# Gathering rows once per block of edges, and finding them in a ring through tables

## What was changed

Each of the 782 blocks is gathered once (98 steps of 8, 784 rows in a pass), in all five passes, into a ring of 48 slots. An item finds its block by a register that holds its slot: tables made in the edge stage give each item's slot, the number of gather steps that must have landed for a step of items, and the number of items that must be done before a gather step may write over its slots. A gather step is reported as landed by GpSimd, after it has issued four gathers of the next one. VectorE multiplies one item to an instruction, and the pick on ScalarE takes 16 copies of 4 columns in the place of one.

```
+BSTEPS = -(-KT // (2 * HALF)) * 2        # 98
+RB = 6 * HALF                            # 48 slots

+def gather_blocks(pool, net, table, slots, index, gathered, indexed, go, landed, freed):
+    def row(s, j):
+        pool.indirect_dma_start(slots[:, s * HALF + j, :], None, table,
+                                bass.IndirectOffsetOnAxis(ap=index[:, s, j:j + 1], axis=0)).then_inc(gathered[s], 16)
+    def step(q, s, turn, first=False):
+        if not first:
+            pool.wait_ge(freed, pool.value_load(net.free_of[0:1, bass.ds(q, 1)], min_val=1, max_val=NIP))
+            pool.sem_inc(go, 1)
+        pool.wait_ge(indexed, q + 1)
+        pool.sem_inc(go, 1)
+        for j in range(HALF // 2):
+            row(s, j)
+        if not (first and s == 0):
+            pool.wait_ge(gathered[(s - 1) % 6], (turn if s else turn - 1) * P + P)
+            pool.sem_inc(landed, 1)
+        for j in range(HALF // 2, HALF):
+            row(s, j)
...
 # gcn_pass, TensorE
                 def sum_up(q, s, turn, fresh=False):
-                    pe.wait_ge(gathered[s], turn * P + P)
+                    pe.load(slot, net.slot_of[0:1, bass.ds(q * HALF, HALF)])
+                    pe.wait_ge(landed, pe.value_load(net.need_of[0:1, bass.ds(q, 1)], min_val=1, max_val=BSTEPS))
+                    pe.sem_inc(reached, 1)
...
-                        pe.matmul(sums[j % 4][:, 0:width], onehot[:, s, j, :], rows[:, s, j, :],
+                        at = pe.snap(slot[j], min_val=0, max_val=RB - 1) * width
+                        pe.matmul(sums[j % 4][:, 0:width], onehot[:, s, j, :], flat_rows[:, bass.ds(at, width)],
...
 # gat_pass, VectorE
-                def multiply(b, s, m):
-                    pair, in_half = slice(2 * m, 2 * m + 2), slice(2 * m % HALF, 2 * m % HALF + 2)
-                    half = msg[:, (2 * s + m // 4) % RING, in_half, 0:D]
-                    dve.tensor_tensor(half.rearrange("p j (h f) -> p j h f", f=HID),
-                                      rows[:, s, pair, 0:D].rearrange("p j (h f) -> p j h f", f=HID),
-                                      over(weight[:, pair, :], HID), ALU.mult).then_inc(ready, 1)
+                def multiply(b, s, k):
+                    row = flat_rows[:, bass.ds(dve.snap(slot[k % HALF], min_val=0, max_val=RB - 1) * GW, D)]
+                    out = msg[:, (2 * s + k // HALF) % RING, k % HALF, 0:D]
+                    dve.tensor_tensor(out.rearrange("p (h f) -> p h f", f=HID), row.rearrange("p (h f) -> p h f", f=HID),
+                                      over(weight[:, k, :], HID), ALU.mult).then_inc(ready, 1)
+                def load_slots(b, u):
+                    dve.load(slot, net.slot_of[0:1, bass.ds(b * SUP + u * HALF, HALF)])
...
-                    ch.mark(dve.tensor_tensor(lg[:, 0, 0:SUP, :], rows[:, s, :, D:GW],
+                    ch.mark(dve.tensor_tensor(lg[:, 0, 0:SUP, :], cols[:].rearrange("p h k -> p k h"),
...
 # gat_pass, ScalarE
                 def pick(b, s, turn):
-                    for u in range(2):
-                        act.wait_ge(gathered[2 * s + u], turn * P + P)
-                    act.activation(cols[:].rearrange("p h k -> p k h"), rows[:, s, :, D:GW], ACT.Copy)\
-                        .then_inc(picked, 1)
+                    act.wait_ge(landed, act.value_load(net.need_of[0:1, bass.ds(b * 2 + 1, 1)], min_val=1,
+                                                       max_val=BSTEPS))
+                    act.sem_inc(reached, 1)
+                    for u in range(2):
+                        act.load(slot, net.slot_of[0:1, bass.ds(b * SUP + u * HALF, HALF)])
+                        for j in range(HALF):
+                            at = act.snap(slot[j], min_val=0, max_val=RB - 1) * GW + D
+                            last = act.activation(cols[:, :, u * HALF + j], flat_rows[:, bass.ds(at, HEADS)], ACT.Copy)
+                    last.then_inc(picked, 1)
...
 # prepare_edges: the source column of each block is turned by TensorE; the source in item order is no longer made;
 # the three tables are made with some 16 small VectorE operations
+                ch.link(dve.tensor_copy(need_i[:], k_all[0:1, HALF - 1::HALF]))
...
+                ch.mark(dve.tensor_scalar(net.free_of[:], last_t[:], float(HALF - RB), 1.0, ALU.add, ALU.max))
...
+                ch.link(dve.tensor_copy(net.slot_of[:], slot_f[:]))
```

More of the change, by code:

```diff
@@ L59 @@
 AX = mybir.AxisListType.X
+assert BSTEPS % 6 == 2 and BSTEPS * HALF <= KP and NIP - (NT - 1) <= BSTEPS * HALF and NIP <= 18 * RB
 assert NS * SUP == NIP and NS % RING == 1 and NIP % P == P // 2
@@ L241, in _ @@
                           allow_small_or_imprecise_dtypes=True).then_inc(padded, 1)
-                for t, v in ((src_i, 0), (dst_i, PAD_DST), (prev_i, PAD_DST), (next_i, PAD_DST)):
+                for t, v in ((src_i, 0), (dst_i, PAD_DST), (prev_i, PAD_DST), (next_i, PAD_DST), (last_i, 0)):
                     pool.memset(t[:], v).then_inc(padded, 1)
@@ L260, in _ @@
             def _(sp):
-                sp.wait_ge(padded, 5)
+                sp.wait_ge(padded, 6)
                 n = 0
@@ L294, in _ @@
                 dve.wait_ge(ready, 1)
-                for c in range(2 * KC):
+                for c in range(3 * KC):
                     dve.wait_ge(turned, c + 1)
-                    t = (hi_t, lo_t)[c // KC]
+                    t = (hi_t, lo_t, net.src_col)[c // KC]
                     dve.tensor_copy(t[:, c % KC * P:(c % KC + 1) * P], bank[c % 8][:, 0:P]).then_inc(copied, 1)
-                dve.wait_ge(copied, 2 * KC)
+                dve.wait_ge(copied, 3 * KC)
                 def low_rows(h, col):
@@ L357, in _ @@
                     ch.mark(dve.tensor_copy(ends[:, :, n, :], dst_f[:, :, at:at + 1].broadcast_to([P, KC, HEADS])))
-                ch.link(dve.tensor_copy(item_b[:], item_f[:]))
+                ch.link(dve.tensor_copy(item_b[:], item_f))
                 dve.sem_inc(root, 1)
-                for n in range(6):
+                for n in range(4):
                     what, s = n // 2, n % 2
@@ L375, in _ @@
                 for n, d in enumerate((d0, d127)):
-                    dve.wait_ge(pe_done, 11 + n)
+                    dve.wait_ge(pe_done, 9 + n)
                     for s, cols in enumerate(ITEM_HALVES):
-                        ch.mark(dve.tensor_copy(d[:, cols], bank[6 + s - 6 * n][0:HEADS, 0:cols.stop - cols.start]))
+                        ch.mark(dve.tensor_copy(d[:, cols], bank[6 + s - 2 * n][0:HEADS, 0:cols.stop - cols.start]))
+                ch.link(dve.tensor_scalar(wrap[:], net.part[0:17, 0:1], 1.0, float(RB), ALU.add, ALU.mult))
+                dve.tensor_scalar(past[:], k_all[0:17, :], wrap[:], None, ALU.is_ge).then_inc(root, 1)
                 ch.mark(dve.memset(link[:, 0:1], -BIG))
@@ L390, in _ @@
                 ch.link(dve.tensor_tensor(d0[:], link[:, 0:NIP], whole_run[:], ALU.min))
-                ch.link(dve.tensor_copy(net.pass_back[:], d0[:].rearrange("h (q k) -> h q k", k=SUP)[:, :, ::-1]))
+                ch.mark(dve.tensor_copy(net.pass_back[:], d0[:].rearrange("h (q k) -> h q k", k=SUP)[:, :, ::-1]))
+                ch.link(dve.tensor_copy(need_i[:], k_all[0:1, HALF - 1::HALF]))
+                ch.mark(dve.tensor_scalar(need_i[:], need_i[:], 3, None, ALU.arith_shift_right))
+                ch.link(dve.tensor_scalar(last_i[:], last_i[:], 7, None, ALU.arith_shift_right))
+                ch.mark(dve.tensor_copy(need_f[:], need_i[:]))
+                ch.link(dve.tensor_copy(last_t[:], last_i[:]))
+                ch.mark(dve.tensor_scalar(net.need_of[:], need_f[:], 1.0, None, ALU.add))
+                ch.link(dve.scalar_tensor_tensor(out=last_t[:], in0=iota_i[0:1, 0:BSTEPS], scalar=float(HALF),
+                                                 in1=last_t[:], op0=ALU.mult, op1=ALU.add))
+                ch.mark(dve.tensor_scalar(net.free_of[:], last_t[:], float(HALF - RB), 1.0, ALU.add, ALU.max))
+                dve.wait_ge(ringed, 1)
+                for s in range(2):
+                    ch.link(dve.scalar_tensor_tensor(out=slot_f[:, s * IC:(s + 1) * IC], in0=bank[4 + s][0:1, 0:IC],
+                                                     scalar=-float(RB), in1=k_all[0:1, s * IC:(s + 1) * IC],
+                                                     op0=ALU.mult, op1=ALU.add))
+                ch.link(dve.tensor_copy(net.slot_of[:], slot_f[:]))
             @block.scalar
@@ L425, in _ @@
                 pe.wait_ge(ready, 1)
-                for c in range(2 * KC):
+                for c in range(3 * KC):
                     if c >= 8:
                         pe.wait_ge(copied, c - 7)
-                    pe.transpose(bank[c % 8][:, 0:P], (hi_f, lo_f)[c // KC][:, c % KC, :], net.ident[:])\
+                    pe.transpose(bank[c % 8][:, 0:P], (hi_f, lo_f, src_f)[c // KC][:, c % KC, :], net.ident[:])\
                         .then_inc(turned, 1)
-                pe.wait_ge(padded, 6)
-                pe.wait_ge(copied, 2 * KC)
```

(108 more changed lines are left out.)

30 lines of the change are left out of this document (16 added, 14 removed).

## The computation

```
def gcn_conv(x, src, dst, W, b):
    h = x @ W
    norm = dinv[src] * dinv[dst]
    agg = segment_sum(h[src] * norm[:, None], dst) + h * (dinv * dinv)[:, None]
    return agg + b

def gat_layer(x, src, dst, W, a_s, a_d, b):        # 4 heads of 64
    h = (x @ W).reshape(N, H, F)
    e = leaky_relu(al_s[src] + al_d[dst], 0.2)
    ee = exp(e - segment_max(e, dst)[dst])
    alpha = ee / (segment_sum(ee, dst)[dst] + 1e-16)
    return segment_sum(alpha[:, :, None] * h[src], dst) + b
```

## Baseline

| | |
|---|---|
| time, median of 3 | 7848.49 us (7840.12 to 7849.81) |
| profiled execution | 7848.53 us, span 7845.9 us |
| GpSimd (POOL) busy | 4408.9 us, 56% |
| TensorE (PE) busy | 5030.0 us, 64% |
| VectorE (DVE) busy | 3963.9 us, 51% |
| ScalarE (ACT) busy | 1173.2 us, 15% |

### Its profile

One profiled execution on the slowest core, in us unless ns is written; L12 is line 12 of the kernel. 1 busy time (PEld: TensorE's weight loads), 2 busy tenths in 40 slices (PEclk: granted clock), 3 DMA queues, 4 the chain that ended last, 5 costly groups with the idle time before them and its releaser, 6 DMA issues. The chain is left out here.

```text
span 7845.9 us, 105393 instructions
## 1 busy us (share of the span) xinstructions
PE 5030.0 (64%) x21871; PEld 3584.3 (46%) x21873; DVE 3963.9 (51%) x11254; ACT 1173.2 (15%) x3527; POOL 4408.9 (56%) x4638
## 2 busy tenths in 40 slices
PE   2454554433334896777774778775677774489996
PEld 2444444433333554444443444443444442477875
DVE  9533333211114214777776677777577776811012
ACT  5111111000000221000003000003000002222221
POOL 9277777577774002777771777772677773022221
PEclk9766666555556787777777777777778776599998
DMA  0334343222221003656663565563565664155656
GB/s 9 105 131 133 129 133 120 76 77 80 77 80 38 8 0 126 190 182 191 189 187 104 181 190 185 186 189 96 185 190 184 188 190 141 38 164 172 181 171 198
DMA packets 613008, 1058.18 MB, mean 135 GB/s; under 512 B 195797, under 2 KB 364956, under 8 KB 612764
## 3 DMA queue, kind: packets, MB, share of 16 engines
q1 hardware_dynamic: 422592, 605.82, 23.3%
q0 software_dynamic: 183808, 443.70, 19.9%
q10 hardware_dynamic: 6364, 6.40, 0.2%
HBM read 913.69 MB, written 140.93 MB: 134 GB/s over the span
## 5 line engine op out<-in xcount | busy, mean ns | idle before, releaser
L1493 POOL DMA_INDIRECT x<-gat_rows,gat_pass_index x2496 | 2375.7, 952 | 830.3 <-issue 726.9
L1905 PE MATMUL gat_pass_sum<-gat_pass_msg,gat_pass_onehot 128*128 128x264 f32 x4992 | 2050.5, 534 | 525.3 <-DVE gat_pass_msg L1563 351.6
L535 POOL DMA_INDIRECT gcn_pass_rows<-gcn_rows,gcn_pass_index x1664 | 1574.0, 946 | 651.0 <-issue 457.1
L1905 PEld LDWEIGHTS gat_pass_sum<-gat_pass_msg,gat_pass_onehot 128*128 128x128 f32 x4992 | 1020.6, 241 | 1157.5 <-DVE acc L1552 620.1
L699 PE MATMUL gcn_pass_sum<-gcn_pass_rows,gcn_pass_onehot 128*128 128x128 f32 (+1 forms) x3328 | 767.8, 425 | 1204.4 <-DMA gcn_pass_rows<-gcn_rows,gcn_pass_index 1204.4
L699 PEld LDWEIGHTS gcn_pass_sum<-gcn_pass_rows,gcn_pass_onehot 128*128 128x128 f32 x3328 | 722.2, 329 | 1251.7 <-issue 1138.6
L656 DVE TENSOR_TENSOR acc<-acc,gcn_pass_sum 128x128 f32 (+1 forms) x1664 | 423.5, 255 | 1540.2 <-PE gcn_pass_sum L699 1356.6
L1552 DVE TENSOR_TENSOR acc<-acc,gat_pass_sum 128x264 f32 x2496 | 1049.1, 420 | 185.0 <-issue 123.2
L1563 DVE TENSOR_TENSOR gat_pass_msg<-x,gat_pass_weight 128x512 f32<-128x512 f32 x1248 | 838.9, 672 | 61.9 <-issue 61.7
L2448 DVE TENSOR_SCALAR moe_xe<-moe_x,moe_scale,moe_shift 128x256 f32<-128x256 f32 x112 | 55.7, 539 | 794.9 <-DMA moe_w<-in_L_ffn_W_dram 784.3
L2395 POOL DMA_INDIRECT slot_rows<-moe_y,moe_target x112 | 110.1, 983 | 596.2 <-DVEq L2458 577.4
(11 more groups left out here) (394 smaller groups left out, 5604.0 us busy)
## 6 DMA issues: line engine op xcount, KB each, us to landing
gat_pass_onehot<-hot SPq DMA_DIRECT2D x156, 1024.0 KB
moe_w<-in_L_ffn_W_dram SPq DMA_DIRECT2D x112, 1024.0 KB
gat_pass_hot_t<-hot_t SPq DMA_DIRECT2D x156, 512.0 KB
hot<-gcn_pass_onehot SPq DMA_DIRECT2D x104, 512.0 KB, 3.4
gcn_pass_onehot<-hot SPq DMA_DIRECT2D x104, 512.0 KB
x<-gat_rows,gat_pass_index POOLq DMA_INDIRECT x2496
gcn_pass_rows<-gcn_rows,gcn_pass_index POOLq DMA_INDIRECT x1664
hot_t<-gcn_pass_turned_sb SPq DMA_DIRECT2D x104, 256.0 KB, 2.1
```

Of the source, the lines that this page charges most:

```text
L535: pool.indirect_dma_start(slots[:, h, j, :], None, table, bass.IndirectOffsetOnAxis(ap=index[:, h, j:j + 1], axis=0))\
L1493: pool.indirect_dma_start(rows[:, s // 2, s % 2 * HALF + j, :], None, table, bass.IndirectOffsetOnAxis(ap=index[:, s, j:j + 1], axis=0))\
L1905: pe.matmul(sums[k % 4][:, 0:MW], onehot[:, s, k, :], msg[:, (2 * s + k // HALF) % RING, k % HALF, :], start=True, stop=True).then_inc(sum ...
```

## On the chip

New time over old: 1.0196, so slower.

The changed kernel took 8003.97 us (median of 4, 7972.61 to 8011.08) beside 7844.31 us for the kernel before: a ratio of 1.0196, 95% interval 1.0167 to 1.0224. It is slower by about 2%. The profiled execution took 7972.61 us, its span was 7970.8 us; it is the shortest of the four, so what follows accounts for 125 of the 160 us.

The account below looks back on a forecast made before the run. The prediction took GpSimd's gathers to set the pace in all five passes: 7848 - 300 (fewer gathers) + 20 (GpSimd's load and wait) + 10 (tables) + 45 (ScalarE) = 7623 us. It predicted 7625 us, 7545 to 7760.

Parts of the forecast that it names:

- GpSimd paces all passes, one gather per 1.25 us: All five edge passes: GpSimd's gathers set the pace; 48 fewer save 60 us per pass, 300 us for five.
- The new register load and the landing wait cost GpSimd 20 us in all: GpSimd's gather steps: each gains a register load and a wait that should be met; 20 us in all.
- the tables cost 10 us: Edge stage: the added table work costs 10 us.
- VectorE waits 4.2 us in a superstep: Attention passes: VectorE, waiting 4.2 us of 20.0, would need 17.9 us after the change, against 18.9 us of gathers.
- The split multiplies and slot loads add 2.1 us to a superstep: VectorE, attention passes: sixteen multiplies replacing eight add 1.3 us, two loads of eight registers 0.8 us.
- The index copies: ScalarE, attention passes: sixteen pick copies, later-told landing and late index copies charged 15 us per pass, 45 us.
- The strongest way to slower: Attention passes: if each multiply with a register address costs 0.65 us, VectorE needs 21.4 us per superstep: 7960 us; slower 0.10.

## Review

### Why the prediction was wrong

The forecast was 7625 us, faster; the kernel became 2% slower, about 160 us.

The main cause: in the attention passes the consumers' loop (VectorE, TensorE and ScalarE, which wait for each other) had about 0.7 us of slack in a superstep of 16 items (20.0 us for its gathers, 19.3 us for the loop), not 4.2 us. Once 48 fewer gathers and a longer VectorE loop crossed, VectorE with its partners set the pace, and the passes went from 1078 us to 1148, 1172 and 1153 us. With VectorE's multiplies put back to eight of 512 columns at a fixed address, 146 us came back.

- *GpSimd paces all passes, one gather per 1.25 us.* Right for the kernel before. For the convolution passes it stayed right: 48 gathers x 1.25 us = 60 us was forecast and each lost 59 us. With the change in these two passes alone the kernel took 0.986 of its time before.
- *The new register load and the landing wait cost GpSimd 20 us in all; the tables cost 10 us.* The first did not show: the convolution passes kept 59 of their 60 us. The tables cost 5 us.
- *VectorE waits 4.2 us in a superstep, so it needs 20.0 - 4.2 + 2.1 = 17.9 us after the change, under the 18.9 us of the gathers.* This is the step that failed, for two reasons. First, the 80.0 us over 19 supersteps behind the 4.2 us hold one wait of 21.3 us at the pass's start, for the first rows. VectorE's waits for TensorE's turned-over logits in the first and second attention pass of the kernel before (us in total, times, longest):

```profile
DVE gat_pass_ahead L1580 <- PE gat_pass_small L1869: 141.6, 50, 20.8
DVE gat_pass_ahead L1580 <- PE gat_pass_small L1869: 173.3, 49, 21.3
```

  Without the first wait of each pass VectorE's idle time there was 2.5, 3.2 and 2.5 us a superstep in the three passes. With 2.7 us, their mean, the same sum gives 19.4 us, already above 18.9 us. Second, this wait is not slack: TensorE turns the logits over after matmuls that need VectorE's products. With the multiplies put back a superstep took 19.8 to 20.6 us on the mean, more than the 18.9 us of its gathers, and VectorE still waited 1.8 to 2.3 us there. In the kernel before, where the gathers were ahead, supersteps still took 18.1 to 18.4 us, and the one with the loop's jump back 21.5 us; that makes 19.3 us. After the change an ordinary superstep took 19.5 us, and VectorE still waited there for TensorE, 28.6 us in 18 supersteps of the second pass, 7.3 us of it in the pass's second superstep and 1.3 us in each of the others:

```profile
L1630 DVE TENSOR_TENSOR gat_pass_msg<-x,gat_pass_weight 128x256 f32<-128x256 f32 x291 | 108.2, 412 | 25.9 <-issue 25.9
...
L1649 DVE TENSOR_TENSOR_SCAN gat_pass_ahead<-gat_pass_runs,gat_pass_small 64x128 f32<-64x128 bf16 x18 | 7.4, 412 | 28.6 <-PE gat_pass_small L1955 28.6
```

  (groups of VectorE from 4300 to 4700 us of the kernel after: busy us, mean ns | idle before). Over the whole passes the wait shrank to 1.7, 1.4 and 1.6 us; it did not go away.
- *The split multiplies and slot loads add 2.1 us to a superstep.* Nearly right in sum. The multiplies of the kernel before, on its page:

```profile
L1563 DVE TENSOR_TENSOR gat_pass_msg<-x,gat_pass_weight 128x512 f32<-128x512 f32 x1248 | 838.9, 672 | 61.9 <-issue 61.7
```

  Busy time rose from 838.9 to 927.8 us over 156 supersteps, 0.6 us each (1.3 forecast, for two neighbours overlap and take 0.75 us together), and idle time ahead of the multiplies from 61.7 to 226.2 us, 1.05 us each (0.8 forecast): 1.6 us.
- *Not in the forecast: VectorE stands still when its loop jumps back*, once in three supersteps, 3 to 4 us in two passes after the change and some 6 us in the other; packets of the instruction queue start in these gaps. The kernel before had such gaps in two of its three attention passes, and all three took 1078 us: while GpSimd paced they cost nothing. Once VectorE paced they cost time. With a VectorE loop of six supersteps, half as many jumps, the gaps over 2 us fell from 191 to 72 us and the kernel took 86 us less.
- *The index copies (ScalarE's copies of the indices for later gathers) hold ScalarE late in a pass: 15 us per attention pass, with the pick.* The mechanism was right and the size too small: with the copies one superstep later the kernel took 66 us less, 22 us per pass. The pick itself costs nothing: with one copy in the place of sixteen the ratio was 1.0216, against 1.0196.
- *The strongest way to slower* named the right engine for a wrong reason, multiplies of 0.65 us. They took 0.41 us, and two together 0.75 us; the loop was short of slack without that.

With the multiplies, the index copies and the loop edges all relieved, the kernel took 0.9808 of its time before. GpSimd then nearly set the pace in the third attention pass alone, which took 34 us less than before, of the 60 us of gathers saved. Not settled: how a gap of 3 to 4 us splits between the fetch and what follows it, why some passes fetch once at the jump, some twice and one not at all, and what the split multiplies and the register loads cost apart from each other.

### What to carry to other kernels

Idle time of an engine beside the bottleneck is not its slack. Take its slack from stretches of the trace in which the bottleneck happens to be ahead: the shortest period that the others then reach, averaged over a whole loop turn with its jump back, is what the pass falls back to when the bottleneck is relieved. When work is taken from the pacing engine and given to another, compare this period, with the added instructions, against the new pace, and look for stalls that the old bottleneck has been hiding. Before a group's wait is divided by its count, look at the longest one: a wait for the first rows of a pass does not belong in the mean.

### What the runs showed of the hardware

- The same VectorE loop, written three times for three passes, had 15 gaps over 2.5 us at its seam in two passes and none in the third (before: 48.1, 0.0 and 53.2 us). In the place without gaps the instruction queue moved one packet in 800 us, in another 72 in 900 us. So a jump back alone does not make the gap, and the loop's length does not either; what it hangs on (where the code lies, what the other engines fetch) is not shown. After the change all three passes had gaps (51.4, 84.5 and 55.1 us of them over 2 us).
- Two neighbouring multiplies of 128x256 on VectorE, 0.41 us each by their records, took 0.75 us together: splitting an instruction of 512 columns (0.67 us) cost 0.08 us, while loading eight registers showed as idle time ahead of the next multiply, 0.57 us on the mean at the first load of a superstep and 0.35 us at the second.
